# A gated cross-attention block with a quantised MLP: one ScalarE step of the attention moves from a tile's second batch to its first

## The chip, the cores and the metric

One core of one Trainium2 chip runs the whole kernel. The metric is the device time of one execution in microseconds (us). Before the change three runs gave 821.5, 820.27 and 821.54 us, a median of 821.5 us.

## The reference

The input x has 32 batches of 64 channels by 512 positions, and so has the context. With a layer norm of x as the query and the context as key and value, each batch goes through an attention over its 512 positions, and then the whole through a gated MLP on quantised numbers:

```python
x = x + tanh(g_xattn) * xattn(layernorm(x), ctx, ctx)
x = x + tanh(g_ffn) * ffn(layernorm(x))
# xattn, for one batch:
q = Wq @ Q + bq; k = Wk @ K + bk; v = Wv @ V + bv
attention = softmax(q.T @ k)
out = gamma * (v @ attention.T) + V
# ffn: 512 -> 2 x 1376 -> 512, activations rounded to fp8 in blocks of 16, weights to int4
```

## The kernel before, in words

Two batches of 64 channels make one tile of 128 partitions by 512 columns, so there are 16 tiles, in 8 pairs. The kernel runs in stages: the weights are quantised and laid out (to about 140 us), the attention goes over all tiles (about 140 to 355 us), the tiles are stored, gathered again and the MLP's two products follow. The change lies in the attention stage alone.

Every engine has its own program, and its instructions run in the order in which they are written. The order across engines comes from semaphores: `since(engine, semaphore, count)` makes an engine's queue wait. `passes_ahead` (L338) calls a stage's body for the pair 0, in a hardware loop for pairs 1 to 5, and for pairs 6 and 7 with less work ahead. `later(ii, u, d)` names the tile d places after tile u of pair ii. A body goes over the four batches n of a pair; u = n // 2 is the tile, b = n % 2 the batch in it. Below, "first batch" is b = 0 and "second batch" b = 1; each has two halves.

For one tile t of the attention stage, the queues hold:

- ScalarE (`attention_pass`, L1102). For each batch: `exp` of half 0 (L1094), `p_upper` of half 0 (L1100, the f16 upper part), `rows_out` (L1088), then the extra steps, `exp` of half 1, an extra step, and `p_upper` of half 1. The extra step of the first batch is `qk_upper` of tile t+2 (L1075). Those of the second batch are `normalise` of tile t+3 (L1060) and `residual_start` of tile t+1 (L1066) before the `exp` of half 1, and `v_upper` of tile t+1 (L1081) behind it.
- VectorE (L1378). For each batch: `row_max` of half 0 of a batch of tile t+1 (L1346), `p_lower` of half 1 of the batch before (L1372), `batch_out` (L1355, L1358), `row_max` of half 1. In the first batch a `stats_x1` (L1376) stands ahead of that second `row_max` and `qk_lower` of tile t+2 (L1333) behind it. In the second batch `v_lower` of tile t+1 (L1339) and `residual` of tile t-1 (L1365) end the batch.
- TensorE (L806). For each batch: `scores` of tile t+1 (L747), `scores_less_max` (L772), in the first batch `project_q` (L724) and `project_k` (L728) of tile t+2, in the second `project_v` of tile t+1 (L735) and `out_transpose` (L803), and `product_v` (L791) and `maxima_to_rows` (L759).
- GpSimd (L533). `p_lower` of half 0 (L512), `split_max` (L522 to L525), and in the second batch `residual_base` of tile t+1 (L530), which waits for `residual_start` of that tile and for `residual` of tile t-1.
- SyncE (L408), which issues the DMAs. `stack` of tile t+2 for its first batch (L400, six copies, behind `qk_lower`), `load_ctx` of tile t+3 (L387), `stack` for its second batch (six copies), and `store_x1` (L406).

`residual_start` computes `z0 = tanh(g) * ct + a bias` from the context tile `ct`. It waits for that tile's load and for `residual_base` of the tile two before, which frees `z0`. `load_ctx` of tile t+3 overwrites the buffer that `residual_start` of tile t+1 reads, so it waits for it, and for `project_v` of tile t+1, which reads the same buffer:

```python
def load_ctx(ii, u):
    src = ctx_in[bass.ds(ii * (2 * P) + u * P, P), :]
    since(sp, z0_ready[u], ii)
    since(sp, v_projected, ii * 2 + u - 1)
    since(sp, k_projected, ii * 2 + u - 1)
    sp.dma_start(ct[u], src).then_inc(ctx_loaded[u], 16)
```

In the last pair there is other work besides: after the first batch of tile 14 ScalarE computes a square root for the second layer norm (`sqrt_var`, L1048, with a table load), for which VectorE waits in `layernorm_scales` (L1318).

Of the kernel before, what the change touches and what calls it, by code (L numbers as in the profile page):

```python
# [69 lines left out]
def flamingo_block(nc, x, ctx_in, w_gu_t, w_down_t, wq_t, wk_t, wv_t, cols, ri_in, ri_mid, out):  # L70
# [23 lines left out]
    with ctx:  # L94
# [238 lines left out]
        def since(eng, sem, count):  # L333

            if not isinstance(count, int) or count > 0:
                eng.wait_ge(sem, count)
# [10 lines left out]
        def later(ii, u, d):  # L347

            return ii + (u + d) // 2, (u + d) % 2, (u + d) // 2
# [647 lines left out]
        def _(act):  # L997
# [50 lines left out]
            def sqrt_var(k, lo, hi):  # L1048
                act.wait_ge(ln_var, k)
                nc.scalar.activation(ln_a[:, lo:hi], var[:, lo:hi], ACT.Sqrt).then_inc(ln_root, 1)  # L1050
# [6 lines left out]
            def normalise(ii, u):  # L1057
                since(act, q_projected, ii * 2 + u - 1)
                t = ii * 2 + u
                nc.scalar.activation(xn[u], X[:, bass.ds(t * N, N)], ACT.Identity, scale=rstd[:, bass.ds(t, 1)],  # L1060
                                     bias=nmr[:, bass.ds(t, 1)]).then_inc(xn_ready[u], 1)

            def residual_start(ii, u):
                since(act, ctx_loaded[u], ii * 16 + 16)
                since(act, z_ready[u], ii)
                nc.scalar.activation(z0[u], ct[u], ACT.Identity, scale=T1, bias=T1GBV).then_inc(z0_ready[u], 1)  # L1066
# [5 lines left out]
            def qk_upper(ii, u):  # L1072
                since(act, k_projected, ii * 2 + u + 1)
                halves_free(ii, u)
                nc.scalar.activation(qk_hl[u][:, 0:N], PR, ACT.Identity, bias=col[:, 4:5]).then_inc(qk_upper_ready, 1)  # L1075

            def v_upper(ii, u):
                since(act, v_projected, ii * 2 + u + 1)

                since(act, pv_done[1], ii * 4 - 4 + 2 * u + 2)  # L1080
                nc.scalar.copy(v_hi[u][:, 0:NT * 2 * (CH + 1)].rearrange("p (m c) -> p m c", c=CH + 1)[:, :, 0:CH],  # L1081
                               PR.rearrange("p (m c) -> p m c", c=CH)).then_inc(v_upper_ready, 1)

            def rows_out(ii, n):
                since(act, max_rows_made, ii * 4 + n + 1)
                since(act, scores_t_ready[1], ii * 4 + n - 3)
                r = slice(3 * QK, 3 * QK + 2)
                nc.scalar.copy(q_st[n][r, :], RT[r, :]).then_inc(max_rows_stacked, 1)  # L1088

            def exp(ii, n, half):  # L1090
                g = ii * 4 + n
                since(act, scores_t_ready[half], g + 1)
                since(act, p_lower_ready[half], g)
                nc.scalar.activation(p32[half], PS[:, 2:4, :].rearrange("p b c -> p (b c)"), ACT.Exp).then_inc(exp_ready[half], 1)  # L1094

            def p_upper(ii, n, half):
                g = ii * 4 + n
                since(act, exp_ready[half], g + 1)
                since(act, pv_done[half], g - 1)
                nc.scalar.copy(p_hi[2 * (n % 2) + half], p32[half]).then_inc(p_upper_ready[half], 1)  # L1100

            def attention_pass(ii, ahead):  # L1102
                for n in range(4):
                    u, b = n // 2, n % 2
                    i2, u2, a2 = later(ii, u, 2)
                    i1, u1, a1 = later(ii, u, 1)
                    i3, u3, a3 = later(ii, u, 3)
                    i1b, n1 = (ii, n + 1) if n < 3 else (ii + 1, 0)
                    exp(ii, n, 0)
                    p_upper(ii, n, 0)  # L1110
                    if n < 3 or ahead >= 1:
                        rows_out(i1b, n1)
                    if b == 1:
                        if a3 <= ahead:
                            normalise(i3, u3)
                        if a1 <= ahead:
                            residual_start(i1, u1)
                    exp(ii, n, 1)
                    if b == 0 and a2 <= ahead:
                        qk_upper(i2, u2)  # L1120
                    if b == 1 and a1 <= ahead:
                        v_upper(i1, u1)
                    p_upper(ii, n, 1)
                    if ahead == 0:
                        if n == 0:
                            sqrt_var(2, 0, E)
                        if n >= 2:
                            x1_out(2 * n - 4)
                            x1_out(2 * n - 3)

            def x1_out(t):

                act.wait_ge(x1_transposed, t + 1)
                if t >= 4:
                    act.wait_ge(x1t_stored[t % 4], t // 4 * 16)
                nc.scalar.copy(xts[t % 4], PS[:, t % 2, :]).then_inc(x1_staged, 1)
# [16 lines left out]
            gate_up_weights_upper(17, 22)  # L1153
            residual_start(0, 0)
            passes_ahead(act, attention_pass)

            for t in range(4, E):
# [605 lines left out]
```

## Time and profile before

| what | us |
|---|---|
| median of three runs | 821.5 |
| lowest and highest run | 820.27 and 821.54 |
| profiled execution, its own time | 819.53 |
| span of its trace, first to last instruction | 817.5 |
| busy in the span: TensorE, VectorE, ScalarE, GpSimd | 624.4, 636.1, 363.7, 327.8 |
| ScalarE busy tenths in slices of 20.4 us within the attention | 8 or 9 |

The busy times are of the whole span, and its stages have different limits: ScalarE is little used in the MLP and nearly full in the attention. The timeline of the attention stage gives the start of each instruction, its length, and in square brackets how long its engine sat idle before it and who released it.

### The profile page before, as it was taken

To read this page: it belongs to the slowest core of one execution; us is meant where nothing else is said; L and a number is where in the kernel's file an instruction comes from. 1 tells how busy PE (TensorE), PEld (TensorE's weight loads), DVE (VectorE), ACT (ScalarE), POOL (GpSimd) and SP (SyncE) were. 2 spreads that over 40 slices of the span, in tenths; PEclk is the share of its full clock that TensorE was granted. 3 is DMA by queue.
4 is the path that set the end of the run, shared out by engine and by line. 5 is a ranking of instruction groups with operands and counts; after the bars stand their busy time and mean duration, and the time that the engine had idled before them with its cause. 6 is when DMAs were issued, how large, how long until landed. Compare 5 with 4: busy or idle time off the path is not lost.

```text
span 817.5 us, 13657 instructions
## 1 busy us (share of the span) xinstructions
PE 624.4 (76%) x4488; PEld 356.4 (44%) x4488; DVE 636.1 (78%) x1227; ACT 363.7 (44%) x459; POOL 327.8 (40%) x332
## 2 busy tenths in 40 slices
PE   0650067888888888654799999999999259999997
PEld 0540044455454545443355555555555134444443
DVE  0899869678787878787678878878885789999990
ACT  0562167898988888852211121121121124333331
POOL 6945521455555555421312112112110256666631
PEclk9885579899999999895799999999999769999999
DMA  5843651122222121146200000000000001111111
GB/s 152 344 173 135 211 187 52 34 75 67 71 66 81 57 81 58 35 130 206 69 35 1 0 0 0 0 0 0 1 26 1 0 0 53 51 64 51 51 53 65
DMA packets 35827, 55.93 MB, mean 68 GB/s; under 512 B 6240, under 2 KB 20576, under 8 KB 35280
## 3 DMA queue, kind: packets, MB, share of 16 engines
q1 hardware_dynamic: 31648, 37.19, 14.0%
q0 software_dynamic: 4144, 18.29, 6.3%
q8 instruction: 20, 0.33, 0.2%
q14 instruction: 15, 0.12, 0.0%
HBM read 30.94 MB, written 18.22 MB: 60 GB/s over the span
## 4 chain that ended last, share of the span: by engine, by line
DVE 46%; PE 27%; issue 12%; ACT 7%; DMA 3%; POOL 2%; DVEq 1%; SPq 1%; POOLq 0%; ACTq 0%
PE PS L928 19%; DVE H L1372 4%; DVE XG L1661 3%; DVE XG L1662 3%; DVE mixed L1346 3%; DVE XG L1264 2%; DVE H L1268 2%; DVE mixed L1697 2%; PE PS L747 2%; ACT H L1094 2%; DVE w_gu L1300 1%; DVE H L1365 1%; POOL w_down L475 1%; ACT H L1066 1%; DVE H L1279 1%
## 5 line engine op out<-in xcount | busy, mean ns | idle before, releaser
L928 PE MATMUL PS<-w_gu,mixed 128*128 128x464 f16 (+1 forms) x1152 | 230.1, 359 | 5.6 <-DVE mixed L1565 4.6
L928 PEld LDWEIGHTS PS<-w_gu,mixed 128*128 128x128 f16 x1152 | 112.4, 98 | 115.1 <-issue 8.8
L980 PE MATMUL PS<-w_down,qa_all 128*128 128x512 f16 (+1 forms) x352 | 105.4, 381 | 0.0
L512 POOL TENSOR_TENSOR H<-H 128x1024 f16<-128x1024 f32 x32 | 78.5, 2452 | 57.4 <-ACT H L1100 56.7
L1346 DVE TENSOR_REDUCE mixed<-PS 128x2 f32<-128x1024 f32 x64 | 78.0, 1218 | 9.1 <-PE PS L747 4.2
L571 POOL TENSOR_TENSOR qa_all<-qa_all,a_blk 128x512 f32<-128x512 f32 x16 | 16.9, 1057 | 156.1 <-DVE qa_all L1486 156.1
L1174 ACT ACTIVATE mixed<-PS,sc 128x464 f32<-128x464 f32 (+1 forms) x48 | 30.6, 637 | 105.4 <-PE PS L928 105.4
L1094 ACT ACTIVATE H<-PS 128x1024 f32<-128x1024 f32 x64 | 65.7, 1026 | 19.4 <-PE PS L772 18.1
L1572 DVE SCALAR_TENSOR_TENSOR H<-PS,sc,mixed 128x464 f32 (+3 forms) x48 | 33.3, 694 | 45.2 <-ACT mixed L1174 45.0
L1100 ACT CAST H<-H 128x1024 f16<-128x1024 f32 x64 | 66.9, 1046 | 1.5
L980 PE MATMUL PS<-w_down,mixed 128*128 128x512 f16 (+1 forms) x176 | 66.9, 380 | 0.0
L791 PEld LDWEIGHTS PS<-mixed,H 128*128 128x128 f16 x1536 | 53.6, 98 | 30.3 <-issue 26.0
L791 PE MATMUL PS<-mixed,H 128*128 128x65 f16 x1536 | 58.0, 194 | 3.6 <-DVE H L1372 3.6
L747 PE MATMUL PS<-H 96*128 96x512 f16 x128 | 40.1, 396 | 23.8 <-DVE mixed L1346 12.4
L1211 ACT ACTIVATE PS<-H 128x1376 f32 (+1 forms) x16 | 21.2, 1322 | 83.3 <-DVE XG L1688 76.8
L1179 ACT ACTIVATE qa_all<-qa_all,sc 128x512 f32<-128x512 f32 x16 | 11.5, 722 | 103.8 <-DVE qa_all L1543 103.8
L980 PEld LDWEIGHTS PS<-w_down,qa_all 128*128 128x128 f16 (+1 forms) x352 | 34.7, 99 | 38.5 <-issue 0.5
L968 PE MATMUL PS<-ident,XG 128*128 128x128 f32 (+1 forms) x176 | 24.7, 294 | 34.4 <-DVE XG L1688 24.6
L627 POOL TENSOR_TENSOR XG<-XG,h_blk 128x1248 f32<-128x1248 f32 x16 | 37.0, 2315 | 25.8 <-DVE XG L1662 25.8
L696 PE MATMUL PS<-ident,XG 128*128 128x128 f32 (+1 forms) x44 | 8.6, 375 | 46.3 <-DVE w_down L1291 43.3
L772 PE MATMUL PS<-H 99*128 99x512 f16 x128 | 39.9, 393 | 4.3 <-ACT H L1094 4.2
L620 POOL TENSOR_TENSOR H<-H,XG (+1 forms) x15 | 38.0, 2533 | 7.0 <-issue 7.0
(184 smaller groups left out, 1198.5 us busy)
## 6 DMA issues: line engine op xcount, KB each, us to landing
H<-XG SPq DMA_DIRECT2D x192, 32.0 KB, 1.8
wt_scratch<-H SPq DMA_DIRECT2D x10, 512.0 KB, 2.7
H<-in_x SPq DMA_DIRECT2D x16, 256.0 KB, 5.1
qa_all<-in_ctx_in SPq DMA_DIRECT2D x16, 256.0 KB, 2.7
x_scratch<-H SPq DMA_DIRECT2D x16, 256.0 KB, 2.0
xt_scratch<-H SPq DMA_DIRECT2D x16, 256.0 KB, 3.0
xg<-x_scratch SPq DMA_DIRECT2D x16, 256.0 KB, 2.7
out_y<-xg SPq DMA_DIRECT2D x16, 256.0 KB, 2.1
```

The costliest lines, as they stand in the source:

```text
L512: nc.gpsimd.tensor_tensor(p_lo[slot], p32[half], p_hi[slot], ALU.subtract).then_inc(p_lower_ready[half], 1)
L620: nc.gpsimd.tensor_tensor(blk(h), blk(h), bc(XG[:, bass.ds(t * P + RCP, HB)], HB), ALU.mult).then_inc(h_divided[u], 1)
L627: nc.gpsimd.tensor_tensor(blk(A), blk(A), bc(h_blk[:, bass.ds(t * HB, HB - OUT_N)], HB - OUT_N), ALU.mult).then_inc(h_rescaled[u], 1)
L747: last = nc.tensor.matmul(PS[:, j, :], q_st[n][0:3 * QK, nt * P:(nt + 1) * P], k_st[n][0:3 * QK, :], start=True, stop=True)
L772: last = nc.tensor.matmul(PS[:, 2 + j, :], k_st[n][0:3 * QK + 3, mt * P:(mt + 1) * P], q_st[n][0:3 * QK + 3, :], start=True, stop=True)
L791: last = nc.tensor.matmul(PS[:, 4 + b, nt * (CH + 1):(nt + 1) * (CH + 1)], p[slot][:, j * N + nt * P:j * N + (nt + 1) * P], v[u][:, c:c + ...
L928: last = nc.tensor.matmul(PS[:, 2 * w + slot, 0:w_n], a[u][:, jt * P:(jt + 1) * P], b[:, cc:cc + w_n], start=(k == 0), stop=(k == 3 * NT - 1))
L980: last = nc.tensor.matmul(PS[:, 6 + u, :], a[u][0:r, it * P:(it + 1) * P], b[0:r, it * N:(it + 1) * N], start=(k == 0), stop=(k == 3 * IT ...
L1094: nc.scalar.activation(p32[half], PS[:, 2:4, :].rearrange("p b c -> p (b c)"), ACT.Exp).then_inc(exp_ready[half], 1)
L1100: nc.scalar.copy(p_hi[2 * (n % 2) + half], p32[half]).then_inc(p_upper_ready[half], 1)
L1346: nc.vector.tensor_reduce(nmx[:, c:c + 2], PS[:, 0:2, :], AX_X, ALU.max, negate=True).then_inc(maxima_ready[half], 1)
L1572: stt(H[:, bass.ds(t * HID + CSTART[c], w_n)], PS[:, 2 + slot, 0:w_n], A_OUT, sg[slot][:, 0:w_n], ALU.mult, ALU.mult).then_inc(h_ready[slo ...
```

## The change

`residual_start` of tile t+1 is issued in the first batch of tile t, behind `rows_out` and ahead of the `exp` of half 1, and no longer in the second batch behind `normalise`. Its waits, its operands and its number stay the same.

```diff
                     if b == 1:
                         if a3 <= ahead:
                             normalise(i3, u3)
-                        if a1 <= ahead:
-                            residual_start(i1, u1)
+                    elif a1 <= ahead:
+                        residual_start(i1, u1)
                     exp(ii, n, 1)
```

## Rows read from the trace of the kernel before

**Rows 1.** Busy time of the engines in three stretches (us, PE, PEld, DVE, ACT, POOL, clock).

```profile
162.52:175.76 13.24, 11.27 (x142) 6.76 (x139) 10.63 (x15) 11.80 (x14) 7.26 (x9) 1.00 0.25 71
...
308.27:321.41 13.14, 11.47 (x142) 6.69 (x139) 10.72 (x15) 11.78 (x14) 7.32 (x9) 1.00 0.23 71
...
175.76:308.27 132.51, 114.37 (x1366) 66.88 (x1363) 106.67 (x141) 117.85 (x140) 73.72 (x90) 1.00 0.23 70
```

**Rows 2.** Timeline of ScalarE in one tile (start, length, idle and releaser).

```profile
281.77 1.02 ACT L1094 ACTIVATE H<-PS 128x1024 f32<-128x1024 f32 x1 [0.64 <-PE PS L772]
...
284.50 0.81 ACT L1060 ACTIVATE xg<-H,ln 128x512 f32 x1
285.22 0.80 ACT L1066 ACTIVATE H<-qa_all,sc 128x512 f32<-128x512 f32 x1
286.04 1.02 ACT L1094 ACTIVATE H<-PS 128x1024 f32<-128x1024 f32 x1
286.96 0.58 ACT L1081 CAST mixed<-PS 128x512 f16<-128x512 f32 x1
...
288.38 1.04 ACT L1094 ACTIVATE H<-PS 128x1024 f32<-128x1024 f32 x1
...
290.66 0.58 ACT L1088 CAST H<-PS 2x512 f16<-2x512 f32 x1 [0.17 <-PE PS L759]
291.63 1.02 ACT L1094 ACTIVATE H<-PS 128x1024 f32<-128x1024 f32 x1 [0.40 <-PE PS L772]
292.63 0.69 ACT L1075 ACTIVATE XG<-PS,col 128x512 f16<-128x512 f32 x1
...
295.02 1.02 ACT L1094 ACTIVATE H<-PS 128x1024 f32<-128x1024 f32 x1 [0.77 <-PE PS L772]
```

**Rows 3.** Timeline of VectorE, TensorE and SyncE's queue in the same tile.

```profile
281.25 3.69 SPq L400 DMA_DIRECT2D H<-XG  x6
...
286.22 0.35 SPq L387 DMA_DIRECT2D qa_all<-in_ctx_in  x1
...
286.35 0.60 PE L747 MATMUL PS<-H 96*128 96x512 f16 x2 [0.38 <-DMA H<-XG]
...
287.58 0.69 DVE L1339 TENSOR_TENSOR mixed<-PS,mixed 128x512 f16<-128x512 f32 x1 [2.11 <-ACT mixed L1081]
...
292.60 1.21 DVE L1346 TENSOR_REDUCE mixed<-PS 128x2 f32<-128x1024 f32 x1
...
293.73 0.74 DVE L1333 SCALAR_TENSOR_TENSOR XG<-PS,col,XG 128x512 f16<-128x512 f32 x1
...
293.96 0.59 PE L747 MATMUL PS<-H 96*128 96x512 f16 x2 [0.52 <-DVE mixed L1346]
```

**Rows 4.** All instances of the step that moves, in the whole trace.

```profile
L1066 ACT ACTIVATE H<-qa_all,sc x16: 797/798/817, 139.6 to 340.0; 128x512 f32<-128x512 f32 x16
```

**Rows 5.** Waits of SyncE's queue, 170 to 330 us (total, times, longest).

```profile
SPq L387 <- ACT H L1066: 6.0, 6, 1.0
```

**Rows 6.** Timeline of the attention's first tile: SyncE's queue and TensorE.

```profile
149.93 4.26 SPq L400 DMA_DIRECT2D H<-XG  x6
...
154.31 0.50 SPq L387 DMA_DIRECT2D qa_all<-in_ctx_in  x1
...
155.49 0.61 PE L747 MATMUL PS<-H 96*128 96x512 f16 x2 [1.67 <-DMA H<-XG]
```

**Rows 7.** Timeline where the loop's last tiles begin, TensorE, ScalarE and VectorE.

```profile
327.78 0.60 PE L747 MATMUL PS<-H 96*128 96x512 f16 x2 [2.17 <-DMA H<-XG]
...
332.39 1.02 ACT L1094 ACTIVATE H<-PS 128x1024 f32<-128x1024 f32 x1 [0.55 <-PE PS L772]
...
336.11 0.20 DVE L1318 RECIPROCAL ln<-ln 128x8 f32<-128x8 f32 x1 [2.19 <-ACT ln L1050]
...
342.28 0.59 ACT L1081 CAST mixed<-PS 128x512 f16<-128x512 f32 x1 [0.37 <-PE PS L735]
```

**Rows 8.** Stack copies issued 320 to 330 us, from issue to landing.

```profile
DMA to landing us min/median/max: 1.8/1.8/3.7
```

## The prediction

> **What bounds the kernel now.** I read the page's slices first to find the stage (the attention, 140 to 355 us), then the busy time by stretches, then the timelines of ScalarE, VectorE, TensorE and SyncE's queue over one tile, and last the chain of waits, to see which of them close a loop.
>
> In steady state the `exp` of half 0 of the second batch starts at 281.77 and again at 295.02 [rows 2]: 13.25 us a tile. It is regular: ten tiles fill the 132.51 us from 175.76 to 308.27, and the tiles beside them take 13.24 and 13.14 [rows 1]. In that stretch ScalarE is busy for 117.85 us, TensorE for 114.37 and VectorE for 106.67 [rows 1]; per tile 11.8, 11.4 and 10.7. No engine is full, so a loop through several of them sets 13.25. The granted clock is 1.00 there, so TensorE is at 2.4 GHz and its clock is no part of it.
>
> The loop shows in the waits. VectorE sits idle for 2.11 us before `v_lower`, released by ScalarE's `v_upper` [rows 3]. `v_upper` has no wait of its own before it [rows 2]: it is late because of what ScalarE does ahead of it. From 287.58 VectorE works through to its `row_max` at 292.60 [rows 3], TensorE's `scores` wait for that `row_max` and start at 293.96 [rows 3], `scores_less_max` follows, and ScalarE's `exp` at 295.02 has waited 0.77 for it [rows 2]. Then ScalarE runs without a gap to the next `v_upper`. So the loop is: ScalarE from 281.77 to 286.96 (5.19 us, `residual_start` among it), from there to `v_lower` 0.62, VectorE 5.02, to `scores` 1.36, to the `exp` 1.06. The sum is 13.25.
>
> **What the change takes away.** The second batch loses the step. Now `normalise` starts at 284.50, `residual_start` at 285.22, the `exp` at 286.04 [rows 2]: 1.54 us from `normalise` to `exp`. Afterwards the `exp` follows `normalise` directly. How soon no row shows, so I bound it: 0.72 if they overlap as `normalise` and `residual_start` do (285.22 − 284.50), 0.82 if the `exp` starts as late behind it as behind `residual_start` (286.04 − 285.22). I take 0.82: it is this `exp`'s own distance from an activation of the same shape, buffers and pointer operands. The loop gets shorter by 0.72, to 12.53 us a tile; by the other bound by 0.82, to 12.43.
>
> **What it adds.** The first batch gets 0.82 us between `rows_out` at 290.66 and the `exp` of half 1 at 291.63. There ScalarE idles 0.40 for TensorE [rows 2], and a further 0.77 before the next tile's `exp` [rows 2], which is 1.17 of cover for 0.82. The `exp` of half 1, `qk_upper` and `p_upper` of the first batch come 0.42 later against the loop, and the 0.77 takes that up. If that cover were gone, the 0.42 would be paid in each tile. `qk_upper` releases VectorE's `qk_lower`, behind which `row_max` is queued: `qk_upper` ends at 293.32 (292.63 + 0.69), `qk_lower` starts at 293.73 because VectorE is busy until then [rows 2, 3], so 0.41 of slack meets 0.42 of delay. I cost that at nothing; the end of the range holds the few hundredths.
>
> Its own waits are long satisfied in the new place: the context tile was loaded two tiles earlier, and the `residual_base` that frees `z0` ran two tiles earlier. GpSimd gets `z0` sooner, but `residual_base` still waits for VectorE's `residual`, so nothing changes on its queue. SyncE's queue is touched: `load_ctx` is issued at 286.22, just after `residual_start` ends (285.22 + 0.80), and the six stack copies ahead of it were out at 284.94 (281.25 + 3.69) [rows 2, 3]. The waits of the queue name that step in 6 tiles, with up to 1.0 us [rows 5]. With `z0` ready a batch earlier, the load and the second six copies go out some 1.2 us sooner. They were not late, so this brings nothing by itself.
>
> **What is late next.** The second loop goes through the DMA. `qk_lower` started a tile earlier at 280.48 (293.73 − 13.25), the first copy was issued at 281.25, `scores` started at 286.35 when the copies had landed [rows 3]. An `exp` can follow 1.06 later, at 287.41; it started at 288.38 [rows 2]. From there, without the waits of 0.17 and 0.40 but with the new 0.82: `rows_out` 2.11 later, the `exp` of half 1 after 0.57 + 0.82, `qk_upper` after 1.00, `qk_lower` after 0.72. That is 292.63, a loop of 12.15 us. It stays 0.38 under 12.53. ScalarE alone needs 11.8 a tile. So the first loop remains the bound, with less room beside it.
>
> **The sum.** There are 16 instances [rows 4]. The one at 139.6 stands ahead of the loop and does not move; 15 do.
> - Tile 0: nothing. The next `scores` at 155.49 waited 1.67 us for the stack copies [rows 6], not for ScalarE.
> - Tile 1: about 0.4, half of a full gain, as the DMA still holds the start of its successor.
> - Tiles 2 to 12: the ten distances of the long stretch and the one of 13.14, 11 × 0.72 = 7.9.
> - Tile 13: nothing. The `scores` at 327.78 waited 2.17 for copies [rows 7]; these follow `qk_lower` and move as a whole.
> - Tile 14: a loss. The `exp` of half 1 at 332.39 waited 0.55 for TensorE [rows 7], so 0.82 − 0.55 = 0.27 is left. Behind it stands the square root for which VectorE waits 2.19 at 336.11 [rows 7]. In the second batch nothing comes back, since `v_upper` at 342.28 waits for TensorE's `project_v` [rows 7].
>
> Together 7.9 + 0.4 − 0.27 = 8.0 us. What follows the attention moves forward as a whole. The profiled execution took 819.53 (2.0 outside its span of 817.5): 811.5 afterwards. The median of the runs lies 1.97 higher, so I predict 813.5 us. By the other bound of the `exp`'s distance the gain is 11 × 0.82 + 0.5 − 0.27 = 9.2, which is 812.3.
>
> **The rivals.** *The DMA loop takes over, on either side.* The load now follows 0.1 us behind the sixth stack copy instead of 1.28 (286.22 − 284.94), with six more copies behind it. If that delays the landing of the first six by d, the second loop is 12.15 + d: no harm below 0.38, a smaller gain above, slower than now from d = 1.10. In the first tile the load was issued at 154.31, 0.12 behind the end of the copies' issue at 154.19 (149.93 + 4.26), and `scores` started 1.30 after that end [rows 6]; in steady state 286.35 − 284.94 = 1.41 [rows 3]. So this row shows d at nothing or less. Against that, one copy near 324 us took 3.7 us to land instead of 1.8 [rows 8], with six others right behind; d = 1.9 is the upper bound.
>
> The Trainium skill speaks for this rival: its page "DMA: Bandwidth & Descriptors", section "Queues, rings and completion order", says that descriptors on one engine are consumed in order, but that a later one may finish its write before an earlier one, so order of issue does not protect the earlier copies. By that rule d could lie anywhere above nothing, and the time between 813.5 and that of the upper bound; the first tile's row speaks against it.
>
> A partial case, d = 0.75, has a loop of 12.90 and a gain of 11 × 0.35 − 0.27 = 3.6: 817.9 us; chance 0.10. The full case, d = 1.9, has a loop of 14.05, 11 × 0.80 + 0.27 = 9.1 slower: 830.6 us; chance 0.08.
>
> *The step is hidden in both places.* If `v_lower`'s wait were set by another input than `v_upper`, say `project_v`, the 2.11 us would only get a new name, and the new place is covered: 821.5 to 821.8 us. For it speaks that a wait is put down to the last releaser only; against it, that `v_upper` starts without any idle time [rows 2]. The same time results if the step did not come earlier, held by its own waits. Chance 0.06.
>
> **How the numbers follow.** My forecast has 0.76; its own range, 811.2 to 814.5, takes in both bounds of the `exp`'s distance and about 1 us of scatter between runs (820.27 to 821.54 before). The range given, 811.0 to 818.0, also reaches over the partial case and leaves out the two others, 0.14, and a little at the ends. About 0.2%, or 1.6 us, is what a measurement can tell from no change. Faster by more is 0.76 + 0.10 = 0.86, within it 0.06, slower 0.08.
>
> **What would show it.** Right: the `exp` distance falls from 13.25 to 12.4 to 12.6 in tiles 2 to 12; VectorE's wait before `v_lower` falls from 2.11 to about 1.4; ScalarE's 0.40 before the `exp` of half 1 is gone and its 0.77 before the `exp` of half 0 falls to about 0.35; the load stands within 0.2 us behind the sixth copy; tile 14 loses 0.3. Wrong: TensorE's `scores` wait longer for the stack copies and the copies take over 1.8 us to land (the DMA rival); or 13.25 stands and `v_lower` waits as long as before.

## The result and the profile after

The kernel after the change took 810.0 us, the median of six runs (807.73 to 811.02). The kernel before, with three more runs beside it, took 819.16 us, the median of six (816.93 to 821.54). The ratio is 0.9885, with a 95% interval from 0.986 to 0.9911: 9.2 us are gone (7.3 to 11.5 by the interval). The forecast was 813.5 us with a range from 811.0 to 818.0. The direction came out; the time lies 1.0 us below the low end.

The profiled execution after took 809.7 us, with a span of 807.7 (before 819.53 and 817.5). Its span is 9.8 us shorter, at a mean granted clock of 0.917 (before 0.916).

The first view is the busy time by stretches after, with the columns of [rows 1]: ten tiles, from one `exp` of half 0 of the second batch to that ten tiles later. The same `exp`s in [rows 1] were 132.51 us apart.

```profile
175.15:300.63 125.48, 112.70 (x1366) 67.56 (x1363) 107.32 (x141) 118.16 (x141) 73.52 (x90) 1.00 0.25 74
```

A tile takes 12.55 us (125.48 / 10) instead of 13.25. The busy times of ScalarE and VectorE are those of before: no work was removed, and the engines stand idle less. The clock is 1.00 in both.

Next is the timeline of ScalarE in one tile, which answers to [rows 2].

```profile
275.54 1.02 ACT L1094 ACTIVATE H<-PS 128x1024 f32<-128x1024 f32 x1 [0.31 <-PE PS L772]
...
278.27 0.81 ACT L1060 ACTIVATE xg<-H,ln 128x512 f32 x1
279.11 1.02 ACT L1094 ACTIVATE H<-PS 128x1024 f32<-128x1024 f32 x1
280.03 0.58 ACT L1081 CAST mixed<-PS 128x512 f16<-128x512 f32 x1
281.44 1.04 ACT L1094 ACTIVATE H<-PS 128x1024 f32<-128x1024 f32 x1
...
283.72 0.58 ACT L1088 CAST H<-PS 2x512 f16<-2x512 f32 x1 [0.17 <-PE PS L759]
284.33 0.81 ACT L1066 ACTIVATE H<-qa_all,sc 128x512 f32<-128x512 f32 x1
285.16 1.02 ACT L1094 ACTIVATE H<-PS 128x1024 f32<-128x1024 f32 x1
286.08 0.68 ACT L1075 ACTIVATE XG<-PS,col 128x512 f16<-128x512 f32 x1
...
288.08 1.03 ACT L1094 ACTIVATE H<-PS 128x1024 f32<-128x1024 f32 x1 [0.38 <-PE PS L772]
```

`exp` follows `normalise` after 0.84 us (279.11 − 278.27), so the second batch has lost 1.54 − 0.84 = 0.70 us. The step (L1066) stands in the first batch and puts 0.83 there; the wait of 0.40 that stood before this `exp` is gone, and the 0.64 and 0.77 before the `exp` of half 0 [rows 2] are down to 0.31 and 0.38.

The third view is the timeline of SyncE's queue, TensorE and VectorE in that tile, which answers to [rows 3].

```profile
275.11 3.70 SPq L400 DMA_DIRECT2D H<-XG  x6
...
279.11 0.35 SPq L387 DMA_DIRECT2D qa_all<-in_ctx_in  x1
...
280.21 0.60 PE L747 MATMUL PS<-H 96*128 96x512 f16 x2 [0.47 <-DMA H<-XG]
...
280.64 0.69 DVE L1339 TENSOR_TENSOR mixed<-PS,mixed 128x512 f16<-128x512 f32 x1 [1.41 <-ACT mixed L1081]
```

`v_lower` (L1339) waits 1.41 us for `v_upper` instead of 2.11, 0.70 less. The load (L387) is issued 0.30 behind the sixth copy (275.11 + 3.70 = 278.81) and no longer 1.28. `scores` follow the sixth copy by 1.40, as before by 1.41: the load right behind the copies delays them by nothing. What is left of SyncE's waits between 170 and 330 us is a single row; the one of [rows 5] is gone:

```profile
SPq L400 <- DVE XG L1333: 38.5, 12, 3.5
```

The last view is the timeline of the loop's last tiles, which answers to [rows 7].

```profile
319.41 0.60 PE L747 MATMUL PS<-H 96*128 96x512 f16 x2 [2.15 <-DMA H<-XG]
...
324.06 1.02 ACT L1094 ACTIVATE H<-PS 128x1024 f32<-128x1024 f32 x1
...
327.78 0.20 DVE L1318 RECIPROCAL ln<-ln 128x8 f32<-128x8 f32 x1 [2.25 <-ACT ln L1050]
...
328.99 1.02 ACT L1094 ACTIVATE H<-PS 128x1024 f32<-128x1024 f32 x1
...
330.39 0.59 PE L747 MATMUL PS<-H 96*128 96x512 f16 x2 [3.44 <-DVE mixed L1346]
...
331.26 1.46 PE L735 MATMUL PS<-XG,qa_all 128*128 128x128 f32 x8
...
332.76 0.59 ACT L1081 CAST mixed<-PS 128x512 f16<-128x512 f32 x1
```

In tile 14 `v_upper` starts 3.77 us after the batch's first `exp` (332.76 − 328.99). Before it was 4.96 (342.28 [rows 7] less the `exp` at 337.32 in that trace). Here time went in a way that the forecast excluded.

The gain, tile by tile, from the starts of the `exp` of half 0 of the second batches in the two profiled executions:

| stretch | before | after | gain | forecast |
|---|---|---|---|---|
| tile 0 | 12.57 | 12.67 | −0.10 | 0 |
| tile 1 | 13.24 | 12.55 | 0.69 | 0.4 |
| tiles 2 to 11 | 132.51 | 125.48 | 7.03 | 7.2 |
| tile 12 | 13.14 | 12.43 | 0.71 | 0.72 |
| from there to tile 14's second batch | 15.91 | 15.93 | −0.02 | −0.27 |
| to tile 15's second batch | 12.98 | 12.26 | 0.72 | 0 |
| from there to the end of the span | 467.2 | 466.4 | 0.7 to 0.8 | 0 |

The row of tile 14's second batch hides two parts. From the first `exp` of tile 14 to that of its second batch it took 8.18 us before and 8.50 after, a loss of 0.32 for the forecast 0.27; the way to that first `exp`, from tile 13's second batch, was 0.30 shorter (7.43 instead of 7.73), which was not forecast.

### The profile page after: what moved, and what is told of

The parts are those of the page before. It is cut to its first block, busy times and chain, and to the rows that moved or that the text cites. A ratio compares the mean times of both kernels' runs of the same rounds, so it can differ in the third digit from the quotient of the medians.

```text
span 807.7 us, 13657 instructions
## 1 busy us (share of the span) xinstructions
PE 619.7 (77%) x4488; PEld 355.7 (44%) x4488; DVE 636.9 (79%) x1227; ACT 364.1 (45%) x459; POOL 326.4 (40%) x332
## 4 chain that ended last, share of the span: by engine, by line
DVE 46%; PE 26%; issue 13%; ACT 8%; DMA 2%; POOL 2%; DVEq 1%; SPq 1%; POOLq 0%; ACTq 0%
PE PS L928 19%; DVE H L1372 4%; DVE XG L1661 3%; DVE XG L1662 3%; DVE mixed L1346 2%; DVE XG L1264 2%; ACT H L1094 2%; DVE H L1268 2%; DVE mixed L1697 2%; DVE w_gu L1300 2%; DVE H L1365 1%; POOL w_down L475 1%; DVE H L1279 1%; DVE XG L1268 1%; DVE h_blk L1583 1%
## 5 line engine op out<-in xcount | busy, mean ns | idle before, releaser
L512 POOL TENSOR_TENSOR H<-H 128x1024 f16<-128x1024 f32 x32 | 76.7, 2398 | 60.4 <-ACT H L1100 57.1
L747 PE MATMUL PS<-H 96*128 96x512 f16 x128 | 39.3, 389 | 26.2 <-DVE mixed L1346 13.7
L1179 ACT ACTIVATE qa_all<-qa_all,sc 128x512 f32<-128x512 f32 x16 | 11.5, 721 | 104.0 <-DVE qa_all L1543 104.0
```

The lines of the kernel that those rows point to most:

```text
L512: nc.gpsimd.tensor_tensor(p_lo[slot], p32[half], p_hi[slot], ALU.subtract).then_inc(p_lower_ready[half], 1)
L747: last = nc.tensor.matmul(PS[:, j, :], q_st[n][0:3 * QK, nt * P:(nt + 1) * P], k_st[n][0:3 * QK, :], start=True, stop=True)
```

## The experiments

The theory: the second batch of ScalarE sets the loop, so what it is relieved of shortens a tile, and the first batch has cover. The rivals: the earlier release of SyncE's load brings the gain (or costs some of it), or the loop through the copies sets the 12.55 now. Beside these stood tile 14, and the question how far the first batch can be loaded. Each edit is shown against the kernel after the change. In the ratios below the kernel before stands at 819.23 us (15 runs beside the first four) or 819.58 (11 runs beside the others).

**Another step in its place.** `normalise` goes to the first batch, and `residual_start` stands in the second again.

```diff
-                        if a3 <= ahead:
-                            normalise(i3, u3)
-                    elif a1 <= ahead:
-                        residual_start(i1, u1)
+                        if a1 <= ahead:
+                            residual_start(i1, u1)
+                    elif a3 <= ahead:
+                        normalise(i3, u3)
```

> The normalise step moves to the first batch and residual_start is back in the second, so the step that frees the context buffer comes as late as in the kernel before. If the loop from ScalarE's second batch over v_upper, VectorE and TensorE sets the tile (the theory), any step of about 0.8 us taken out of the second batch does: 12.5 to 12.6 us from one tile's exp to the next, and 8 to 10 us faster than before. If the gain came from SyncE, whose load and second six copies go out earlier once residual_start is early (the rival), the tile stays at 13.2 and the time is that of before within 1.5 us.

It took 812.2 us (810.86 to 813.26), ratio 0.9931 [0.99, 0.9963]: 7.0 us less than before, where 8 to 10 were forecast. Tile by tile it is the same as the change; windows of ten tiles, then the load in SyncE's timeline:

```profile
175.32:300.78 125.46, 112.57 (x1364) 67.46 (x1361) 107.33 (x141) 118.08 (x142) 73.45 (x90) 1.00 0.25 74
```

```profile
279.44 0.35 SPq L387 DMA_DIRECT2D qa_all<-in_ctx_in  x1
```

The tile is 12.55 us again (125.46 / 10), so the second batch gains from losing a step of this length, whichever it is. The load still waits for `residual_start` (1.1 us in 5 places), but it goes out 0.48 behind the sixth copy, which was out at 278.96, and not 1.28 as in the kernel before. So this run alone does not separate the load from the step; the load held back, below, does. Of the 2 us by which the whole is slower than the change, the profiled execution shows 3.38 more from tile 14 to tile 15 (15.64 instead of 12.26, below) and 1.95 less just before (13.98 instead of 15.93); for the other executions it is not shown.

**Both steps in the first batch.** With the second batch relieved by twice as much, the loop through the copies should take over.

```diff
-                    if b == 1:
+                    if b == 0:
                         if a3 <= ahead:
                             normalise(i3, u3)
-                    elif a1 <= ahead:
-                        residual_start(i1, u1)
+                        if a1 <= ahead:
+                            residual_start(i1, u1)
```

> Both normalise and residual_start stand in the first batch, none in the second. The theory has two loops: that over v_upper falls by another 0.7 to about 11.8 us, but the one through qk_lower, the stack copies and the first batch, 12.15 now, gets 0.7 to 0.8 more and becomes the bound: 12.9 to 13.0 us a tile, so 4 to 5 us slower than the changed kernel and 4 to 6 faster than before. If only the second batch matters (the rival), the tile falls to 11.9, what ScalarE needs, and the kernel is 7 us faster than the changed one.

It took 817.39 us (814.66 to 818.99), ratio 0.9971 [0.9948, 0.9994]. Ten tiles by windows, then one tile in the timeline of VectorE, TensorE and ScalarE:

```profile
177.49:306.49 129.00, 111.91 (x1363) 65.81 (x1362) 106.48 (x141) 116.96 (x141) 66.08 (x90) 1.00 0.23 72
```

```profile
272.16 0.69 DVE L1339 TENSOR_TENSOR mixed<-PS,mixed 128x512 f16<-128x512 f32 x1 [0.37 <-ACT mixed L1081]
...
272.94 0.60 PE L747 MATMUL PS<-H 96*128 96x512 f16 x2 [0.77 <-DMA H<-XG]
...
274.01 1.02 ACT L1094 ACTIVATE H<-PS 128x1024 f32<-128x1024 f32 x1 [0.94 <-PE PS L772]
```

12.90 us a tile. VectorE's wait for `v_upper` has shrunk to 0.37; the idle time now stands before `scores`, which wait 0.77 for the copies, and before the `exp` behind them. This is the second loop of the prediction: 12.15 with one step in the first batch, and 0.72 more with two (`residual_start` overlaps `normalise`), 12.87. It is real, its size was right, and with one step it lies under the first loop. The whole came out 1.8 us ahead of the kernel before, where 4 to 6 were forecast: the profiled execution took 13.99 us in tile 0 instead of 12.57, and 16.37 instead of 15.91 up to tile 14's second batch. Why is not shown.

**The load held back.** The step stays in its new place, and `load_ctx` waits for `v_upper` besides, so that it is no earlier than it was.

```diff
                 since(sp, k_projected, ii * 2 + u - 1)
+                since(sp, v_upper_ready, ii * 2 + u - 1)
                 sp.dma_start(ct[u], src).then_inc(ctx_loaded[u], 16)
```

> As the changed kernel, but load_ctx waits for v_upper of the tile too, so that the load and the second six stack copies go out over 1 us later, about as before the change. Theory: within 1 us of the changed kernel, 12.5 us a tile, and the landing of the first six copies unchanged at 1.3 to 1.4 us behind their issue. Rival, the early load costs something in the changed kernel: up to 3 us faster than it. Rival, the early load is part of the gain: slower than it by over 2 us.

It took 810.51 us (808.4 to 812.86), ratio 0.9894 [0.9852, 0.9935]. This kernel's lines are one higher than those of the others. Its SyncE and TensorE in one tile:

```profile
263.41 3.71 SPq L401 DMA_DIRECT2D H<-XG  x6
...
268.48 0.60 PE L748 MATMUL PS<-H 96*128 96x512 f16 x2 [0.43 <-DMA H<-XG]
...
269.22 0.34 SPq L388 DMA_DIRECT2D qa_all<-in_ctx_in  x1
```

The load is now 2.10 us behind the sixth copy (263.41 + 3.71 = 267.12), and `scores` follow that copy by 1.36 instead of 1.40. Eight tiles took 100.40 us, 12.55 each; one beside them, with a late copy, took 14.10 (the last section has it). The early load neither helps nor hurts.

**The old place in the last pair only.** All tiles up to 13 as after the change, tile 14's second batch as before it.

```diff
+                        if a1 <= ahead and ahead == 0:
+                            residual_start(i1, u1)
-                    elif a1 <= ahead:
+                    elif a1 <= ahead and ahead > 0:
                         residual_start(i1, u1)
```

> As the changed kernel, but in the last pair (tile 14 alone has the step there) residual_start stays in the second batch. From the first exp of tile 14 to the first of its second batch 8.2 us as before instead of 8.5 (the square root's delay of 0.3 is gone). If the 1.2 us which the second batch of tile 14 gained came from having one step less ahead of v_upper, v_upper comes 0.8 to 1.2 us later than in the changed kernel against that exp, and the whole is 0.5 to 0.9 slower. If they came from the granted clock alone, which was 1.00 where the kernel before had 0.75, the distance depends on the clock in this run: within 0.5 us of the changed kernel at clock 1.00 from the exp to v_upper.

It took 811.19 us (807.91 to 812.95), ratio 0.9898 [0.9852, 0.9943]; the total can't be told from that of the change. From tile 14's first `exp` to that of its second batch it took 7.66 us, not the 8.2 forecast. `v_upper` came 4.49 us behind that second `exp`, against 3.77 with the change: 0.72 later, between the two answers that were forecast (0.8 to 1.2, or within 0.5). The timeline of GpSimd, VectorE and ScalarE behind tile 14's second batch shows what came in between:

```profile
336.86 2.20 POOL L512 TENSOR_TENSOR H<-H 128x1024 f16<-128x1024 f32 x1
337.00 3.14 DVE L1374 TENSOR_TENSOR H<-H 128x1024 f16<-128x1024 f32 x1
...
340.23 1.02 ACT L1094 ACTIVATE H<-PS 128x1024 f32<-128x1024 f32 x1 [2.85 <-DVE H L1374]
```

VectorE's `p_lower` (L1374 here) takes 3.14 us instead of 1.21 behind a GpSimd instruction that started 0.14 earlier, and the `exp` behind it waits 2.85. The first experiment shows the same (3.14, and 15.64 us between the two second batches). The forecast for this run had no such wait.

**The change again**, without an edit, with more runs of before.

> The changed kernel itself once more, on the chip of the next three. 12.54 to 12.55 us a tile in steady state; 8 to 10 us faster than before. In tile 14 the distance from the first exp of the second batch to v_upper is 3.7 to 3.8 us if TensorE's clock is full there and 4.9 to 5.0 if it is half; if the second batch had gained from the step's place alone, it is 3.7 to 3.8 at either clock.

It took 810.68 us (808.21 to 812.45), ratio 0.9898 [0.9877, 0.9919], with 12.55 us a tile (125.49 / 10). The result repeats. In tile 14 `v_upper` came 4.11 us behind the `exp`, between the two distances that were forecast: the granted clock was 1.00 from 328.00 to 331.30 and 0.53 from there to 333.15, while `project_v` ran. The kernel before spread from 816.47 to 822.21 over its 11 runs.

**The step later in the first batch**, behind `qk_upper`, which takes it out of the loop through the copies and leaves the second batch alone.

```diff
-                    elif a1 <= ahead:
-                        residual_start(i1, u1)
...
                         qk_upper(i2, u2)
+                    if b == 0 and a1 <= ahead:
+                        residual_start(i1, u1)
```

> As the changed kernel, but residual_start stands behind qk_upper in the first batch, so that it is off the loop through qk_lower and the stack copies (12.15 us, which falls to 11.3). The theory that the loop over v_upper alone sets the tile: still 12.5 to 12.6 us a tile, within 1.5 us of the changed kernel. If the loop through the copies has any part in the 12.55, the tile gets shorter by more than 0.05.

It took 810.59 us (809.44 to 813.03), ratio 0.989 [0.9869, 0.9911], and 12.55 us a tile (125.48 / 10). With 0.8 us less in the copies' loop nothing changes: that loop has no part in the 12.55.

**`v_upper` ahead of the `exp`.** If the first loop still binds, another step taken from in front of `v_upper` must pay again.

```diff
+                    if b == 1 and a1 <= ahead:
+                        v_upper(i1, u1)
                     exp(ii, n, 1)
...
-                    if b == 1 and a1 <= ahead:
-                        v_upper(i1, u1)
```

> As the changed kernel, but v_upper stands ahead of the second batch's exp of half 1. The loop over v_upper gets shorter by that exp, 0.9, to 11.6 us; the loop through qk_lower and the copies then sets the tile: 12.1 to 12.25 us, 4 to 5 us faster than the changed kernel. If instead the exp of half 1, now 0.5 later, holds TensorE's next batch (the rival), the tile stays above 12.4.

It took 806.55 us (804.02 to 809.04), ratio 0.9847 [0.9824, 0.987]. One tile by windows:

```profile
273.15:285.34 12.19, 10.94 (x140) 6.59 (x137) 10.61 (x15) 11.91 (x15) 6.60 (x9) 1.00 0.24 75
```

Ten tiles took 122.31, 12.23 each. The first loop was the bound, and 0.32 a tile comes out of it, not the 0.92 of an `exp`. The time is the forecast one, but the bound that was forecast for it, the loop through the copies, is not what the timeline shows: in this tile ScalarE has no idle time at all, though it is busy for 11.91 of 12.19 us: the rest lies in steps of 0.02 to 0.06 from one instruction's end to the next's start. ScalarE itself is full.

**Both together**, `v_upper` ahead of the `exp` and the step behind `qk_upper`.

> v_upper first as in the run before, and residual_start behind qk_upper as in the one before that. Both loops are then under what ScalarE needs by itself, 11.8 to 11.9 us: 11.9 to 12.1 us a tile, 5 to 7 us faster than the changed kernel. If ScalarE waits elsewhere (TensorE is busy 11.3 a tile), 12.1 to 12.3.

It took 805.63 us (801.84 to 806.33), ratio 0.9834 [0.9816, 0.9852], with 12.28 us a tile (122.79 / 10). The tiles did not get shorter, so nothing speaks for the copies' loop as what held 12.23. ScalarE waits 0.22 us for TensorE in one tile here, so it is not quite full in this order, and what holds the 12.28 is not shown. It is the fastest median here, 4.4 us under the change; that it is faster than the one before it (by 0.9 us, with intervals that overlap) is not shown.

## Why the prediction failed, and where it held

*The loop, its working and its price held.* The forecast of 12.53 us a tile stands against 12.55, and the bound that was taken (0.82 from `normalise` to `exp`) against 0.84; the other bound, 0.72, was wrong. Of the signs it named, these came: VectorE's wait at 1.41 for "about 1.4", ScalarE's 0.40 gone, its 0.77 at 0.31 to 0.38 for "about 0.35", tile 14's loss (0.32 up to its second batch). The load stood 0.30 behind the sixth copy, not "within 0.2". Tiles 2 to 12 gave 7.74 us for 7.9. In tile 1 the gain came nearly in full.

*The rivals fell.* The delay d of the copies by an early load is nothing: 1.40 with it, 1.36 with the load held back. By the rule of the Trainium skill ("DMA: Bandwidth & Descriptors", section "Queues, rings and completion order"), that a later descriptor may finish its write before an earlier one, d could have been positive; no run here shows it so. The step was not hidden in both places either. The loop through the copies exists but needs two steps in the first batch to bind (12.90).

*First failing step: the base.* "The median of the runs lies 1.97 higher, so I predict 813.5 us", and a scatter of "about 1 us" for the range. Both rest on three runs, from 820.27 to 821.54. Over 15 and 11 runs the kernel before spread over 8.3 and 5.7 us with medians of 819.23 and 819.58: the profiled execution, at 819.53, was a typical one, and those three were not. Of the 3.5 us between 813.5 and 810.0, 2.3 are this base (821.5 − 819.16). The sum against the profiled execution's own time alone was 811.5, still 1.5 above the result, so the base is the larger part of the miss and not all of it.

*Second failing step: tile 14's second batch.* "In the second batch nothing comes back, since `v_upper` at 342.28 waits for TensorE's `project_v`." The stretch from there to tile 15 gave 0.72 us. What I had not read is the clock of that wait. Before, in the windows over the stretch from `scores` to `v_upper`, it was granted 0.53, near the lower level of 1.2 GHz, and the timeline of TensorE shows `scores`, `scores_less_max` and `project_v` at 1.01, 1.06 and 1.85 us, where the run with the old place in the last pair has 0.59, 0.59 and 1.05 at a granted clock of 1.00:

```profile
338.70:342.28 3.58, 3.55 (x14) 2.65 (x15) 2.66 (x4) 3.14 (x5) 2.69 (x4) 0.53 0.02 5
```

```profile
338.73 1.01 PE L747 MATMUL PS<-H 96*128 96x512 f16 x2 [3.35 <-DVE mixed L1346]
339.54 1.06 PE L772 MATMUL PS<-H 99*128 99x512 f16 x2
340.39 1.85 PE L735 MATMUL PS<-XG,qa_all 128*128 128x128 f32 x8
```

After, the windows of the same work show the fall later, within `project_v`:

```profile
330.30:331.20 0.90, 0.81 (x4) 0.48 (x5) 0.90 (x1) 0.88 (x2) 0.03 (x1) 1.00 0.00 0
...
331.20:332.76 1.56, 1.56 (x12) 1.53 (x11) 1.53 (x4) 1.52 (x3) 1.56 (x1) 0.68 0.00 0
```

TensorE had stood idle before that for 3.35 us in one and 3.44 in the other, for the same `row_max`, so the idle time alone does not tell them apart. The profiled executions in which `v_upper` stands in its old order, sorted by the `scores`:

| kernel | step in tile 14 | `scores`, L747, us | `project_v`, us | first `exp` to `v_upper` | to tile 15's `exp` |
|---|---|---|---|---|---|
| before | second batch | 1.01 | 1.85 | 4.96 | 12.98 |
| load held back | first | 1.01 | 1.85 | 4.95 | 12.98 |
| both steps in the first batch | first | 1.01 | 1.89 | 4.98 | 13.01 |
| another step in its place | second | 0.86 | 1.05 | 4.48 | 15.64 |
| step behind `qk_upper` | first | 0.59 | 1.92 | 4.29 | 12.32 |
| the change | first | 0.59 | 1.46 | 3.77 | 12.26 |
| the change again | first | 0.59 | 1.81 | 4.11 | 12.26 |
| old place in the last pair | second | 0.59 | 1.05 | 4.49 | 15.66 |

With `scores` at the lower clock the step's place makes no difference (4.96, 4.95 and 4.98), as the forecast said; with `scores` at the full clock `v_upper` in the old place follows its `exp` without a wait, so the step ahead of that `exp` counts, and the place is worth up to 0.72 in `v_upper`'s start (4.49 − 3.77).

The 0.72 up to tile 15 is another length. `v_upper` came 1.19 us earlier after than before (4.96 − 3.77), but the first `exp` of the next batch stands 6.55 us behind this batch's before and 6.57 after. The gain comes at the `exp` of half 1 behind it, which waited before, and waits no longer after, for VectorE's `p_lower` (L1372), queued behind `v_lower` and so behind `v_upper`:

```profile
347.34 1.02 ACT L1094 ACTIVATE H<-PS 128x1024 f32<-128x1024 f32 x1 [0.77 <-DVE H L1372]
```

```profile
338.29 1.02 ACT L1094 ACTIVATE H<-PS 128x1024 f32<-128x1024 f32 x1
```

The load held back shows the same wait (0.76) with the step in its new place. So the 0.72 in this pair of profiles came with the clock and not with the step alone. What makes the clock fall earlier or later in an execution stays open. Old place, full clock and no collision did not occur together, so what the distance to tile 15 would be then is not shown.

*The rest.* "What follows the attention moves forward as a whole" left 0.7 to 0.8 us out. Over the ten profiled executions that stretch ran from 466.0 us (another step in its place) to 468.0 (the step behind `qk_upper`), so 0.7 to 0.8 is within what single executions differ by, and nothing here ties it to the change. Together the gain was 9.2 us for 8.0, which is the other 1.2 of the 3.5; the interval of the ratio, 7.3 to 11.5 us, takes in the 8.0, so this part is read from the two profiled executions only.

## What to carry to other kernels

Move a step out of the part of an engine's program that the binding loop runs through, and price it by the distance between starts of a like pair, not by busy time; it was right here to 0.02 us a tile. Read the granted clock of a wait before costing it: a wait that stands at the lower clock in one execution may not stand in the next. Take the base and the scatter from more than three runs, or from the profiled execution's own time, and let the range hold their spread.

## What was not expected of the hardware

*VectorE and GpSimd shut each other out.* `p_lower` has two inputs in SBUF on either engine. Alone it took 1.21 us on VectorE and 2.13 to 2.20 on GpSimd in the last tiles. With GpSimd first by 0.14 us VectorE's took 3.14, and ended 1.08 behind GpSimd's (340.14 and 339.06): as if it had begun only then. With VectorE first, in the timeline of the kernel before, it is GpSimd's that grows:

```profile
346.03 1.21 DVE L1372 TENSOR_TENSOR H<-H 128x1024 f16<-128x1024 f32 x1
346.05 3.19 POOL L512 TENSOR_TENSOR H<-H 128x1024 f16<-128x1024 f32 x1 [0.22 <-ACT H L1100]
```

The Trainium skill says so in "SBUF — State Buffer", section "Who interferes with whom": a VectorE instruction with two SBUF inputs and a GpSimd instruction that reads SBUF exclude each other, and the one that starts first holds the shared ports to its end. The trace agrees in both orders; no run here took the shared port away to prove it. Which of the two started first, by 0.02 or 0.14 us, decided over 1.9 us on the path.

*A single copy can be late.* In the run with the load held back, one tile took 14.10 us instead of 12.55; its `scores` waited for a copy that landed late:

```profile
187.48 0.60 PE L748 MATMUL PS<-H 96*128 96x512 f16 x2 [1.85 <-DMA H<-XG]
```

Over the six copies ahead of it, issued from 180.3 to 183.4, the trace gives this:

```profile
DMA to landing us min/median/max: 1.8/1.9/4.0
```

The sixth took 4.0 us, and the load of that tile stood ahead of all six, not behind. So a late copy, as in [rows 8], needs no load behind it. The DMA view of that run from 179 to 188 us has one packet of another queue, a fetch of instructions:

```profile
q8 instruction: 1, 0.02, 0.7%
```

It ran at 185.4, while the sixth copy was under way (183.4 to 187.4). Of the 1680 stack copies issued after 140 us in the ten traces 45 took 2.8 us or more, and each of the 45 was under way while such a fetch ran; of the 1328 that took under 2.0 us, 73 were. The copy of 3.7 us in [rows 8] is among the 45, and so is one of 3.6 after the change, for which tile 13's `scores` wait. No run changed the fetches, so it is not shown that they are the cause.

*ScalarE's need is more than its busy time.* I put it at 11.8 us a tile from the busy time; in the order with `v_upper` ahead of the `exp` it is full at 12.19.
